# Spline layers of a graph network: states spread by 0/1 products, dense statistics on ScalarE, weights loaded in layer 0

## What was changed

The third axis's factors are transposed in the setup, stored to DRAM and read back for each block with one factor row on 32 partitions. Four products with 0/1 matrices (`pick`) take the place of the first transpose and of the four behind the spreading; VectorE then multiplies their result straight into `TT`. The dense statistics become two accumulating passes of ScalarE, and the leaky step of layer 1 becomes two ScalarE passes and a second GpSimd add. The dense input has four buffers in place of two. The weights of all three layers are loaded at block 4 of layer 0 and rearranged at its block 25. Some small tiles move into spare parts of larger ones (left out of the diff).

```diff
@@ setup: transposed factors
+            for k2 in range(KS):
+                e.wait_ge(s["f2c"], k2 + 1)
+                e.dma_start(g["b2flat"][k2].rearrange("(h r c) -> r h c", h=2, c=P), f2[:, k2]).then_inc(s["f2s"], 16)
...
+                for h in range(2):
+                    mm = e.transpose((pd, pd2)[k2 % 2][0:HR, h, :], g["basis"][:, 2, h * HR:(h + 1) * HR, k2], ident)
...
+                e.tensor_copy(f2[:, k2], (pd, pd2)[k2 % 2][0:HR, 0:2, :]).then_inc(s["f2c"], 1)
@@ layer0: weights on ScalarE
+                if i == 4:
+                    for l in range(3):
+                        for k2 in range(KS):
+                            e.dma_start(g["Wk"][32 * k2:32 * k2 + 32, l], g["a"][f"W{l + 1}"][16 * k2:16 * k2 + 16].rearrange("k c o -> c k o")).then_inc(s["ws"], 16)
...
+            def spline_weights(i, k, j):
+                if i == BLOCKS // 2:
+                    e.wait_ge(s["ws"], 16 * 3 * KS)
+                    for l in range(3):
+                        e.copy(g["Wl"][:, l], g["Wk"][:, l].rearrange("p k f -> p f k"))
@@ spline, GpSimd
+                if l == 1:
+                    e.tensor_tensor(zs[:, k], zs[:, k], yz[:, i % RING], ALU.add).then_inc(s["zl"], 1)
+                    e.wait_ge(s["zl"], i + 1)
+                    e.tensor_tensor(zv[:, k], zv[:, k], zs[:, k], ALU.add).then_inc(s["zy"], 1)
+                    return
@@ spline, SyncE
-            for k2 in range(KS):
-                e.dma_start(Wk[32 * k2:32 * k2 + 32], Ws[16 * k2:16 * k2 + 16].rearrange("k c o -> c k o")).then_inc(s["w"], 16)
-                after(e, s["zy"], i - 1)
+                after(e, s["zy"], i - RING + 1)
+            def factors(i, k, j):
+                after(e, s["ttc"], i - 1)
+                for k2 in range(KS):
+                    e.dma_start(b2[32 * k2:32 * k2 + 32, k], g["b2flat"][k2].rearrange("(q b p) -> b q p", q=Q, p=P)[i].partition_broadcast(32)).then_inc(s[f"b2{k}"], 16)
+            staged(e, (0, factors), (0, load), (1, store))
@@ spline, TensorE
-                e.transpose(pt[:, :], hs[:, :], ident).then_inc(s["t1"], 1)
...
-                    mm = e.transpose(ptt[:, q, :], T4[:, q].rearrange("p k f -> p (k f)"), ident)
+                    mm = e.matmul(ptt[:, q, :], pick[:, q, :], at(HS, i), start=True, stop=True)
@@ spline, ScalarE
-                e.activation(hs[:, :], lk[:, :], ACT.Identity, bias=C, scale=A).then_inc(s["hs"], 1)
+                e.activation(at(HS, i), lk[:, :], ACT.Identity, bias=C, scale=A).then_inc(s["hs"], 1)
-                e.copy(TT[:, k], ptt[:, :, :]).then_inc(s["ttc"], 1)
+                if l == 1:
+                    e.activation(zs[:, k], pz[:, :], ACT.Relu, bias=parts[:, 1:2], scale=1.0 - SLOPE)
+                    e.activation(zv[:, k], pz[:, :], ACT.Identity, bias=parts[:, 0:1], scale=SLOPE).then_inc(s["zv"], 1)
...
+                e.activation(seen[:, 0], zv[:, k], ACT.Identity, accum_out=g["stats"][:, i, 0:1])
+                e.activation(seen[:, 1], zv[:, k], ACT.Square, accum_out=g["stats"][:, i, 1:2]).then_inc(s["st"], 1)
@@ spline, VectorE
-                    copy(e, at(HS, i), hs[:, :]).then_inc(s["hsd"], 1)
-                    copy(e, hs[:, :], at(HS, i)).then_inc(s["hs"], 1)
-                e.tensor_tensor(T4[:, :, :, :], bc_mid(pt[:, :].rearrange("p (q f) -> p q f", q=Q), KS), bc(b2, F), ALU.mult).then_inc(s["t4"], 1)
+                e.tensor_tensor(TT[:, k], ptt[:, :, :], b2[:, k], ALU.mult).then_inc(s["ttc"], 1)
-                e.bn_stats(g["stats"][:, bass.ds(i, 1), :].rearrange("p b c -> p (b c)"), zv[:, k]).then_inc(s["st"], 1)
```

More of the change, by code:

```diff
@@ L300, in setup @@
                               "wT wTc wc wcc sg cc cd raw prow row z zz pcol col cnt tt shift diff part ns prv rr rawb prowb rowb "
-                              "pcj colj pcb colb bwd trb trbc rev")
+                              "pcj colj pcb colb bwd trb trbc rev f2 f2t f2c f2s")
         zero = sb(c, "zero", [P, P])
@@ L306, in setup @@
         hb = sb(c, "hb", [HR, 2, 2], I32)
-        rf = sb(c, "rf", [HR, 5, 2, P])
+        rf = g["HDW"][0:HR, 28:33].rearrange("p b w c -> p (b w c)").rearrange("p (n h c) -> p n h c", n=5, h=2)
         fb = sb(c, "fb", [HR, 2, 2, P], BF16)
         real = sb(c, "real", [HR, 2, P])
-        p3r = sb(c, "p3r", [HR, 2, 3 * P])
+        p3r = g["HDW"][0:HR, 34:37].rearrange("p b w c -> p (b w c)").rearrange("p (h c) -> p h c", h=2)
         et = sb(c, "et", [P, ROWS])
@@ L320, in setup @@
         nsE, bE = sb(c, "nsE", [P, ROWS]), sb(c, "bE", [P, ROWS])
+        f2 = g["HDW"][0:HR, 0:4].rearrange("p b w c -> p (b w c)").rearrange("p (k h c) -> p k h c", k=KS, h=2)
         p3 = HS[:, 0:3 * ROWS].rearrange("p (d r) -> p d r", d=3)
@@ L357, in _ @@
             e.dma_start(tsh[0:1, 1, :], tt[HR - 1:HR, 0, :]).then_inc(s["shift"], 16)
+            for k2 in range(KS):
+                e.wait_ge(s["f2c"], k2 + 1)
+                e.dma_start(g["b2flat"][k2].rearrange("(h r c) -> r h c", h=2, c=P), f2[:, k2]).then_inc(s["f2s"], 16)
             e.wait_ge(s["flat"], 96)
+            e.wait_ge(s["f2s"], 16 * KS)
         @block.scalar
@@ L442, in _ @@
             mm.then_inc(s["p3t"], 1)
+            for k2 in range(KS):
+                e.wait_ge(s["bk"], k2 + 1)
+                after(e, s["f2c"], k2 - 1)
+                for h in range(2):
+                    mm = e.transpose((pd, pd2)[k2 % 2][0:HR, h, :], g["basis"][:, 2, h * HR:(h + 1) * HR, k2], ident)
+                mm.then_inc(s["f2t"], 1)
             e.wait_ge(s["vec"], 16 * len(early))
@@ L581, in _ @@
                 e.tensor_scalar(g["basis"][:, :, :, k], bt[:, 0], 0.0, None, ALU.max).then_inc(s["bk"], 1)
+            for k2 in range(KS):
+                e.wait_ge(s["f2t"], k2 + 1)
+                e.tensor_copy(f2[:, k2], (pd, pd2)[k2 % 2][0:HR, 0:2, :]).then_inc(s["f2c"], 1)
             e.wait_ge(s["wT"], 1)
@@ L605, in layer0 @@
     with ExitStack() as c:
-        s = sems(c, nc, "l0", "const bsame blast perm vec wcd same g hit cp pk " + GATHER + " sent row0 row1 att0 att1 " + ln_sems("e")
+        s = sems(c, nc, "l0", "const bsame blast perm vec wcd same g hit cp pk ws " + GATHER + " sent row0 row1 att0 att1 " + ln_sems("e")
                  + " xt gau g2 g3 ex m mw hi r1 mid lo sc eq cb ld0 ld ld2 ld3 addi sum av pad")
@@ L615, in layer0 @@
         x, sq, sd, h, m = (sb(c, n, [P, P]) for n in ("x", "sq", "sd", "h", "m"))
-        att, gq, gs = sb(c, "att", [P, 2, P, 3]), sb(c, "gq", [P, 3, P]), sb(c, "gs", [P, P])
+        att = g["HDW"][:, 30:33].rearrange("p b w c -> p (b w c)").rearrange("p (k c d) -> p k c d", k=2, d=3)
+        gq, gs = sb(c, "gq", [P, 3, P]), sb(c, "gs", [P, P])
         picked, found = sb(c, "picked", [P, Q, P]), sb(c, "found", [P, Q, PART])
@@ L620, in layer0 @@
         mw3 = sb(c, "mw3", [P, Q, 3, F], BF16)
-        junk, sc, cb, ld = sb(c, "junk", [P, Q, P]), sb(c, "sc", [P, Q]), sb(c, "cb", [P, 2, Q]), sb(c, "ld", [P, Q])
+        junk = g["HDW"][:, 28:30].rearrange("p b w c -> p (b w) c")
+        sc, cb, ld = sb(c, "sc", [P, Q]), sb(c, "cb", [P, 2, Q]), sb(c, "ld", [P, Q])
         av, ai = sb(c, "av", [P, 2, Q, F]), sb(c, "ai", [P, 2, Q], I32)
@@ L776, in _ @@
                    (3, found_rows[2]), (3, found_rows[3]),
+                   (1, spline_weights),
                    (1, gaussian),
@@ L878, in place @@
         xe, sqe, sde, he = sb(c, "xe", [P, 2, 2 * P]), sb(c, "sqe", [P, 2 * P]), sb(c, "sde", [P, 2, 2 * P]), sb(c, "he", [P, 2 * P])
-        xz, sqz, sdz, hz = sb(c, "xz", [P, 2, NB]), sb(c, "sqz", [P, NB]), sb(c, "sdz", [P, 2, NB]), sb(c, "hz", [P, 2, NB])
+        xz, sqz, sdz, hz = sb(c, "xz", [P, 2, NB]), sb(c, "sqz", [P, NB]), sb(c, "sdz", [P, 2, NB]), g["MSG"][:, 0:2 * NB].rearrange("p (k c) -> p k c", k=2)
         tab = g["table"][0:N, :].rearrange("(q b p n) w -> b p q (n w)", q=Q, b=BLOCKS, p=NP)
@@ L1046, in spline @@
     with ExitStack() as c:
-        s = sems(c, nc, f"sp{l}", "w wp " + GATHER + " yi0 yi1 yo0 yo1 ex ev lk ey hs hsd t1 t4 cf tt ttc y prod red m mw "
+        s = sems(c, nc, f"sp{l}", GATHER + " yi0 yi1 yi2 yi3 yo0 yo1 ex ev lk ey hs zs pk b20 b21 cf tt ttc y prod red m mw "
                  "zh zr zv zl zy st ag")
-        px, pt = psum(c, "px", [P, P]), psum(c, "ptm", [P, P])
+        px = psum(c, "px", [P, P])
         ptt = psum(c, "ptt", [P, Q, P])
@@ L1053, in spline @@
         pm, pz = psum(c, "pm", [P, P]), psum(c, "pz", [P, NB])
[L1054 to L1057, removed]
+        Wl = g["Wl"][:, l - 1]
+        if l > 1:
+            gx, v, lk = sb(c, "gx", [P, 2, Q, F]), sb(c, "v", [P, P]), sb(c, "lk", [P, P])
+        if l == 1:
+            seen, zs = sb(c, "seen", [P, 2, NB], BF16), g["early"][:, 0:2 * NB].rearrange("p (k c) -> p k c", k=2)
+        else:
+            seen = g["early"][:, 0:NB].bitcast(BF16).rearrange("p (k c) -> p k c", k=2)
+        parts = sb(c, "parts", [P, 2])
+        b2, pick = sb(c, "b2", [P, 2, Q, P]), sb(c, "pick", [P, Q, P])
```

(105 more changed lines are left out.)

8 lines of the change are left out of this document (1 added, 7 removed).

## The program it belongs to

```python
def _sconv(x, src, dst, basis, wi, W, R, b):
    z = jnp.einsum('nc,kco->nko', x, W)              # 64 kernels of 32 x 32
    for s in range(basis.shape[1]):                  # 8 corners of a 4x4x4 grid
        msg = msg + basis[:, s, None] * z[src, wi[:, s]]
    agg = segment_sum(msg, dst) / clip(cnt, 1.0)
    return agg + x @ R + b
...
x = _bn(_leaky(_sconv(x0, ..., W1, R1, b1)) + x0, g1, be1)
x = _bn(_leaky(_sconv(x, ..., W2, R2, b2)) + x, g2, be2)
x = _bn(_sconv(x, ..., W3, R3, b3) + x, g3, be3)     # _bn: mean and variance over all nodes
```

## The kernel as it stood

| what | measured |
|---|---|
| time, median of 3 executions | 4580.8 us (4571.4 to 4586.96) |
| the profiled execution, its time and span | 4598.97 us, 4597.2 us |
| VectorE, TensorE, ScalarE, GpSimd busy | 3293.5, 2839.4, 1467.6, 2658.9 us |
| granted TensorE clock, spline layer 1 (1314 to 1694 us) | 0.96 |
| the same, layer 2 (1890 to 2290) and 3 (2460 to 2820) | 0.95, 1.00 |
| VectorE products in 380 us of layer 2 (1880 to 2260) | 171, so 8.89 us for the four of a block |
| VectorE products in 350 us of layer 3 (2440 to 2790) | 166, so 8.43 us a block |
| VectorE's `lk` waited for ScalarE in those two stretches | 21.4 and 30.6 us |

### Profiler output for the unedited kernel

How to read it: one execution, slowest core, us unless ns; L and a number is a source line. 1 busy time by engine, 2 the same in 40 slices (tenths; PEclk the granted TensorE clock), 3 DMA queues, 4 the chain that set the end, 5 groups by cost and what they waited for, 6 DMA issues and landing times. The chain is left out here.

```text
span 4597.2 us, 45855 instructions
## 1 busy us (share of the span) xinstructions
PE 2839.4 (62%) x11009; PEld 1586.8 (35%) x11009; DVE 3293.5 (72%) x7249; ACT 1467.6 (32%) x3159; POOL 2658.9 (58%) x2658
## 2 busy tenths in 40 slices
PE   2665654545567774777647776556477667668753
PEld 1444443222223233333333333333233232256643
DVE  3666664676679988899888888656488688767521
ACT  1555543333322222333223332223143343323221
POOL 1888886777721116555465655756455354477476
PEclk9955555777689998999889999656588788889877
DMA  6333332343322211444314442499664474389300
GB/s 186 50 47 48 49 46 37 99 108 101 97 74 67 67 54 37 66 64 66 52 36 68 71 66 54 41 62 64 66 79 78 58 74 79 53 36 37 18 11 10
DMA packets 371099, 284.81 MB, mean 62 GB/s; under 512 B 127330, under 2 KB 369924, under 8 KB 370151
## 3 DMA queue, kind: packets, MB, share of 16 engines
q0 software_dynamic: 92896, 35.52, 23.9%
q1 hardware_dynamic: 275678, 229.23, 17.2%
q10 hardware_dynamic: 2264, 17.12, 1.1%
HBM read 165.54 MB, written 132.81 MB: 65 GB/s over the span
## 5 line engine op out<-in xcount | busy, mean ns | idle before, releaser
L201 POOL DMA_INDIRECT gx<-runs,ptrI x800 | 757.7, 947 | 504.5 <-issue 218.4
L1123 PE MATMUL py<-Wl,TT 128*128 128x512 f32 x1200 | 631.2, 630 | 30.0 <-DVE prod L1213 30.0
L1070 POOL TENSOR_TENSOR zv<-zv,yz 128x500 f32<-128x500 f32 x150 | 186.5, 1244 | 620.9 <-DVE zv L1200 498.3
L188 POOL DMA_INDIRECT gx<-runs,ptrI x400 | 382.2, 955 | 141.0 <-issue 94.3
L1213 DVE TENSOR_TENSOR prod<-py,cf 128x512 f32<-128x512 f32 x600 | 409.0, 682 | 25.1 <-PE py L1123 22.2
L1222 DVE TENSOR_REDUCE msg<-prod 128x32 f32<-128x512 f32 x600 | 407.8, 680 | 20.6
L676 POOL DMA_INDIRECT table<-av,ai x200 | 329.7, 1649 | 96.0 <-issue 60.0
L173 DVE RECIPROCAL sd<-sd 128x256 f32<-128x256 f32 (+1 forms) x150 | 222.3, 1482 | 183.1 <-ACT sd L110 182.7
L1123 PEld LDWEIGHTS py<-Wl,TT 128*128 128x128 f32 x1200 | 209.0, 203 | 241.0 <-ACT TT L1157 95.2
L668 POOL DMA_INDIRECT gx<-in_x,inI x200 | 211.5, 1058 | 127.0 <-issue 118.3
L722 PE MATMUL ps<-MSG,G 100*128 100x257 bf16 (+2 forms) x1200 | 228.1, 378 | 63.2 <-ACT found L768 63.2
(11 more groups left out here) (389 smaller groups left out, 7490.1 us busy)
## 6 DMA issues: line engine op xcount, KB each, us to landing
yz<-yf SPq DMA_DIRECT2D x150, 250.0 KB, 2.9
yf<-zv SPq DMA_DIRECT2D x150, 250.0 KB, 2.4
runs<-ag SPq DMA_DIRECT2D x300, 64.0 KB, 1.6
gx<-runs,ptrI POOLq DMA_INDIRECT x1200, 4.7
row<-srcflat SPq DMA_DIRECT2D x200, 64.0 KB
xi<-xsd SPq DMA_DIRECT2D x100, 128.0 KB, 10.5
table<-in_x ACTq DMA_DIRECT2D x1, 12500.0 KB, 47.8
tb<-table SPq DMA_DIRECT2D x50, 250.0 KB
```

The costliest lines, as they stand in the source:

```text
L188: e.indirect_dma_start(dst[:, k, q, :], None, src, index_column(table, i, q)).then_inc(s[f"got{k}"], 16)
L201: e.indirect_dma_start(dst[:, r, q, :], None, src, index_column(table, i, q)).then_inc(s[f"got{r}"], 16)
L1070: e.tensor_tensor(zv[:, k], zv[:, k], yz[:, k], ALU.add).then_inc(s["zy"], 1)
L1123: e.matmul(py[bank[q]][:, :], TT[:, k, q, :], Wl[:, :, :], start=True, stop=True).then_inc(s["y"], 1)
```

## Expected

VectorE was taken to set the pace of the spline layers, with gather waits in layers 2 and 3; 60 + 60 + 32 - 4 = 148 us took 4581 to about 4433; predicted 4430 us, between 4375 and 4490.

## On the chip

Run time went up by 3.8%.

The changed kernel takes 4757.2 us (median of 4, 4753.5 to 4761.7) against 4581.5 us before: ratio 1.0385, 95% interval 1.0373 to 1.0398. It is slower by 176 us, where 148 us less were forecast.

The account below looks back on a forecast made before the run.

Parts of the forecast that it names:

- VectorE sets the pace and loses 1.4 us a block in layer 1, of which 1.2 count (60 us): Layer 1: VectorE loses statistics (0.67 us), leaky step (0.68) and states copy (0.22), overlapping by 0.08; 50 blocks give 60 us.
- TensorE comes close to VectorE but holds: Layer 1: TensorE swaps five transposes for four two-pass products and comes close to VectorE, so 1.2 of 1.4 us counts.
- Layers 2 and 3 gain 0.6 us a block (60 us): VectorE loses statistics and a 0.24 us copy, about 0.75 us a block; 0.6 counted, 100 blocks give 60 us.
- The weights' loads at the layers' starts give 32 us: Layer starts: ScalarE's 45.6 us wait for weights goes; layers 2 and 3 then meet their first gather, so 32 us.
- Setup and layer 0 pay 4 us: Layer 0 and setup pay some 4 us for the loads, the transposed factors and their store.
- ScalarE has room: Spline layers: ScalarE gains two statistics passes and loses one copy, but has room; no time was charged.
- The way to the slower side: broadcasts delay the gathers by 2.5 us a block, 250 us: Layers 2 and 3: broadcasts share DMA engines with gathers; 250 us added gives 4680 us; slower had chance 0.03.

## Review

### Why the prediction failed

The main cause of the 176 us is a ring through SyncE's order that the forecast never added up. In layer 1 the norm of block n, the dense result of block n-1 behind it on ScalarE, GpSimd's add, the store, and the load of block n+1 behind that store follow one another; the ring was some 6.7 us long before, hidden under VectorE's 7.6 us a block. The change put 1.87 us of broadcast issues between store and load, and its second ScalarE pass and GpSimd add, net of the leaky step, lengthened the way from norm to store from 3.4 to 4.6 us; the ring became 9.5 us and set the pace. ScalarE's wait for the load went from 0.3 to 724.3 us. With nothing but SyncE's load moved two blocks ahead of the broadcasts the kernel took 4546.5 us, 211 us less than the changed one, and with nothing but the order of two steps on ScalarE swapped (the dense result of block n-1 ahead of the norm of block n) it took 4545.2 us. The forecast put the broadcasts' issues on SyncE and the wait for the dense load at nothing.

Step by step:

- *VectorE sets the pace and loses 1.4 us a block in layer 1, of which 1.2 count (60 us).* This is the step that failed: VectorE set the pace before, but not after the change, because the ring lay only some 0.9 us below its 7.6 us and grew past it to 9.5. As changed, layer 1 took 472.0 us, 89 us more. The removal itself was right: with the ring cut, VectorE was busy 293.3 us of 300 and layer 1 took 307.9 us against 382.7, 75 us less, so that 1.5 us a block counted and not 1.2.
- *TensorE comes close to VectorE but holds.* Right: with the ring cut, the eight passes of the 0/1 products and all other products fit into 6.16 us a block of layer 1.
- *Layers 2 and 3 gain 0.6 us a block (60 us).* Wrong. They lost 37 and 36 us in the changed kernel, and with the load two blocks ahead they still took 452.9 and 428.4 us, about 10 us each more than before. The forecast saw that the gathers come behind the dense add, but counted 0.6 of VectorE's 0.75 us all the same. The gathers were the wait there, 145.2 us of TensorE's time with the load ahead, and the broadcasts made it worse: with these left out as well the layers took 424.9 and 398.5 us, 17 and 20 us less than before the change. With the broadcasts kept and the gathers started one block earlier, in four buffers, they took 374.6 and 358.0 us, 68 and 61 us less than before; that kernel took 4409.8 us. So the gain was there, but only behind this second wait.
- *The weights' loads at the layers' starts give 32 us.* Wrong, it was about 2 us in all. Layer 1's first product came 1.5 us later though the layer began 2.4 us later; the stretch between layers 1 and 2 became 1.2 us shorter and that between layers 2 and 3 0.2 us longer. In layer 1 ScalarE began to rearrange the weights 3.5 us behind SyncE's first issue of the layer (1306.41 to 1309.94 us); after the change the first norm came 5.0 us behind it (1308.67 to 1313.71 us), its load behind four broadcasts in SyncE's order. In layer 2 before the change the rearranging began at 1822.65 us and the first gathered rows reached TensorE only at 1825.90 us. The 45.6 us were waits of ScalarE, which was not the last to be ready.
- *Setup and layer 0 pay 4 us.* The sign was right, the size 2.4 us.
- *ScalarE has room.* Right as busy time, wrong as order. It was busy 34% of the span and yet stood in the ring, because the dense result (`zv`) waited in line behind a norm that waited for a load. The count of its new passes also left out the second one of the leaky step in layer 1, which lies in the ring, as does GpSimd's second add (1.24 us).
- *The way to the slower side: broadcasts delay the gathers by 2.5 us a block, 250 us.* The sign came true by another road. With the load two blocks ahead and the broadcasts left out for all but two blocks a layer, the kernel took 4497.2 us, some 48 us less than with them, in layers 2 and 3 and not in layer 1. So they cost about 0.6 us a block of these layers and not 2.5: a real but second cost. Their place ahead of the load was the first.

The idle TensorE also lost clock: the granted clock over layer 1 (1330 to 1780 us) was 0.86 in the changed kernel, 0.96 before (1314 to 1694 us), and 1.00 (1330 to 1630 us) with the load ahead. At the lower of its two levels (1.2 GHz) the two passes of the dense product took 1.87 us against 1.00 at the higher (2.4 GHz). The ring's own 9.54 us hold no TensorE row, and the clock came back with the ring cut, so the lower clock is taken to follow from the waits there and not to cause them; no run varied it alone.

The layers' totals, the ring's rows and the two cuts agree on the main cause. What stays open is how the 48 us of the broadcasts split between their bytes and their issues, whether the buffers or the place of the add freed the gathers, and how long the kernel would take with both rings cut and the broadcasts gone; that was not tried.

### What to carry to other kernels

Before taking work off the busiest engine, add up each closed chain that crosses engines and queues (load, compute, store, next load), in the order in which each engine takes its instructions, and compare it with the block's period: here such a ring had some 0.9 us of slack, and the change added 2.9 us to it. A ring of buffers gives nothing while the load stands behind a store in the same in-order queue; the load must be issued blocks ahead in that queue too. The Trainium skill ("DMA: Bandwidth & Descriptors", Rules for kernel authors) puts it as "Issue the DMA early, do compute, wait on its semaphore late"; here moving the load two blocks ahead in SyncE's order was worth 211 us, with the same buffers. A removed wait counts only if its engine was the last to be ready.

### What the runs showed of the hardware

- Four broadcasts of 64 KB took SyncE 1.87 us to issue, 0.43 each in the median; one of 256 KB took 0.54 us. But in layer 1, without gathers, the load of 250 KB behind the single one landed 5.8 us after its issue in the median, and behind the four 2.7 us, no later than before the change (2.9 us). Over all three layers the medians were 6.5, 3.5 and 2.9 us.
- A statistics pass of ScalarE over 128x500 took 0.61 us, and reading its accumulator another 0.19 us.
- With gathers issued further ahead, in four buffers in place of two, the DMA engines' share in layer 3 rose from 0.61 to 0.73 while the layer became 16% shorter (428.4 to 358.0 us): the gathers had been short of early issue, not of DMA engines.
